# Zeroing on VectorE, and a new order of the work ahead of and inside the first experts, in a quantised transformer block

### What does this kernel compute?

```python
xn = _layernorm(x)
# experts (B=2, D=512, 3 experts, the top 2 of each batch, chosen by its first token)
modality_ratio = mean(abs(xn[:, 307:])) / (mean(abs(xn[:, :307])) + 1e-08)
gate_scores = softmax(concat([xn, modality_ratio]) @ gate_w + gate_b)
top_val, top_idx = top_k(gate_scores, 2); top_val /= sum(top_val) + 1e-08
for i in range(2):
    j = top_idx[:, 0, i]
    moe_out += top_val[..., i:i+1] * (act_j(xn @ w1[j] + b1[j]) @ w2[j] + b2[j])
# block: every W is a 4-bit code looked up in a table of 16 values, times a scale
# for 64 values; every layer has a low-rank term of rank 16 beside it
attn = (q(xn) + k(xn) + v(xn)) / 3
x1 = xn + o(attn)
s = x1 + down(silu(gate(x1)) * up(x1))     # 1,792 hidden values
out = x + s * silu(moe_out)
```

### What does the change do?

The two memsets that zero the low-rank operands move from GpSimd to VectorE. Ahead of the experts the statistics, scales and normalisations of batch 0 are interleaved anew, the two scaled identities are made later, and tile 7 is normalised behind the first weights. In pass 0 the router's products run one tile at a time, the second weight is fetched, split and finished sooner (its staging buffer trades places with that of the first weight), and the choice of gates is finished later. In pass 1 the transposes of batch 1 come one for every second tile, and the last three go into the second half. `SLOT_STEPS` is dealt anew, and each low-rank product goes to the tile just before its use.

```diff
@@ -109,7 +109,8 @@
         reg_b = sb("reg_b", [P, NST * D], F32)
         xs_first = reg_b[:, 0:HALF * D].rearrange("p (s d) -> p s d", d=D)
         wpair = reg_b[:, 4096:8192].bitcast(F16).rearrange("p (w h k f) -> p w h k f", w=2, h=2, k=KT)
-        wstage = reg_b[:, 0:4096].rearrange("p (w n) -> p w n", w=2)
+        wstages = reg_b[:, 0:4096].rearrange("p (w n) -> p w n", w=2)
+        wstage = [wstages[:, 1, :], wstages[:, 0, :]]
         x1T = reg_b[:, :].bitcast(F16).rearrange("p (h k t) -> p h k t", h=2, k=KT)
 
 
@@ -358,12 +359,12 @@
             VEC_FIRST += [(q, 1)] + after[0:1] + [(q, 2)] + after[1:2] + [(q, 3), (q, 4)] + after[2:3] + [(q, 5)]
             SCA_FIRST += [(q, e) for e in range(NTERM)] + ([(q - 1, HIGH)] if q > ATTN else [])
         MOE_TILES = 16 * 2 * B
-        SLOT_STEPS = [0, 0, 0, 4, 0, 0, 0, 0, 0, 0, 0, 2, 1, 2, 3, 2,
-                      0, 0, 1, 0, 0, 1, 3, 2, 2, 3, 4, 1, 0, 3, 3, 3,
-                      3, 0, 0, 0, 2, 3, 3, 3, 4, 4, 2, 2, 4, 4, 3, 4,
-                      2, 0, 0, 3, 2, 3, 2, 3, 4, 3, 3, 3, 3, 3, 3, 2,
-                      5, 4, 5, 4, 1,
-                      3, 3, 3, 2, 3, 3, 3, 3, 3, 2, 3, 3, 3, 3, 3, 2]
+        SLOT_STEPS = [0, 0, 0, 0, 0, 0, 0, 0, 0, 1, 1, 0, 1, 2, 2, 2,
+                      1, 1, 0, 0, 1, 3, 3, 3, 3, 3, 1, 2, 2, 3, 2, 3,
+                      1, 0, 0, 2, 3, 3, 3, 3, 0, 2, 4, 1, 4, 4, 4, 4,
+                      1, 2, 0, 2, 3, 3, 3, 3, 3, 3, 3, 3, 3, 3, 3, 3,
+                      5, 5, 4, 4, 1,
+                      3, 3, 3, 3, 3, 3, 3, 3, 3, 3, 3, 3, 3, 3, 3, 0]
         VEC_FIRST = dealt(VEC_FIRST, SLOT_STEPS)
         SCA_FIRST = followed(SCA_FIRST, VEC_FIRST)
 
@@ -371,8 +372,7 @@
         LORA_AT = {}
         lora_slot = {q: j for j, steps in enumerate(VEC_FIRST) for q, n in steps if n == LORA and has_lora(q)}
         for q, j in lora_slot.items():
-            before = lora_slot.get(q - 2 if q >= ATTN + 2 else None if q >= ATTN else q - 1 if q % 4 == 0 else q - 3, -3)
-            LORA_AT.setdefault(max(j - 2, min(before + 2, j - 1)), []).append(q)
+            LORA_AT.setdefault(j - 1, []).append(q)
 
 
 
@@ -429,7 +429,7 @@
             def load_w(j, n, w):
 
                 sp.wait_ge(w_ready[w], n + 1)
-                sp.dma_start(wstage[:, w, :].rearrange("p (k f) -> p k f", k=KT),
+                sp.dma_start(wstage[w].rearrange("p (k f) -> p k f", k=KT),
                              (w1, w2)[w][bass.ds(j, 1), :, :].rearrange("a (k p) f -> p (a k) f", p=P)).then_inc(w_in[w], 16)
 
             load_x(0)
@@ -448,13 +448,14 @@
             load_x(6)
             j = expert(0)
             load_b1(j, 0)
+            sp.wait_ge(xt_ps, 4)
+            load_w(j, 0, 1)
             sp.wait_ge(setup_done, 2)
             for p in range(4):
                 load_codes(p)
             sp.dma_start(ascl[:, :, :], attn_scales).then_inc(attn_in, 16)
+            load_scales_o(0)
             sp.wait_ge(xt_ps, HALF)
-            load_w(j, 0, 1)
-            load_scales_o(0)
             j = expert(1)
             load_w(j, 1, 0)
             load_b1(j, 1)
@@ -524,8 +525,6 @@
         def _(gp):
 
             gp.sem_inc(mix_free, 1)
-            nc.gpsimd.memset(lora[:, 0:5, :], 0.0).then_inc(lora_zero, 1)
-            nc.gpsimd.memset(stack[:, :], 0.0).then_inc(stack_zero, 1)
             gp.wait_ge(factors_hi, 2)
             gp.wait_ge(factors_lo, 2)
             for h in range(2):
@@ -595,7 +594,7 @@
 
             def w_high(w):
 
-                nc.scalar.activation(wpair[:, w, 0, :, :], wstage[:, w, :].rearrange("p (k f) -> p k f", k=KT),
+                nc.scalar.activation(wpair[:, w, 0, :, :], wstage[w].rearrange("p (k f) -> p k f", k=KT),
                                      ACT.Copy, scale=WS).then_inc(w_hi[w], 1)
 
             def exps(b):
@@ -605,15 +604,16 @@
 
             nc.scalar.activation(warm[:, :], epst[:, :], ACT.Sqrt)
             stds(0, 2)
+            absolute_raw(0)
+            absolute_raw(1)
             stds(2, 4)
-            absolute_raw(0)
             token_high(0)
-            absolute_raw(1)
+            absolute_raw(2)
             stds(4, 6)
-            absolute_raw(2)
             absolute_raw(3)
+            absolute_raw(4)
             stds(6, 8)
-            for t in range(4, HALF):
+            for t in range(5, HALF):
                 absolute_raw(t)
             for t in range(1, 4):
                 token_high(t)
@@ -675,17 +675,19 @@
                                                  bias=b1t[:, slot, f:f + 1], scale=1.0 / WS).then_inc(act_ready, 1)
                             if n == 0 and t in (1, 2):
                                 token_high(5 + t)
-                            if n == 0 and t in (3, 4):
-                                factor_high(t - 3)
-                            if n == 1 and t:
-                                token_high(HALF + t)
-                            if t == (5 if n == 0 else 1):
+                            if n == 0 and t in (4, 5):
+                                factor_high(t - 4)
+                            if n == 1 and t % 2:
+                                token_high(HALF + (t + 1) // 2)
+                            if t == (3 if n == 0 else 1):
                                 act.wait_ge(w_in[1], 16 * n + 16)
                                 w_high(1)
                             first_steps(g)
                 if n == 0:
                     exps(0)
                     stds(HALF, NST)
+                if n == 2:
+                    exps(1)
                 for s in range(8):
                     g = 16 * n + 8 + s
                     if s == 2 and n + 1 < 2 * B:
@@ -698,8 +700,8 @@
                         absolute(HALF + s, act32[:, s % ACT_BUFS, :])
                         if s == 4:
                             token_high(HALF)
-                    if n == 1 and s == 5:
-                        exps(1)
+                    if n == 1 and s in (1, 3, 5):
+                        token_high(HALF + 4 + (s + 1) // 2)
                     if slot == 0:
                         if s == 0:
                             act.wait_ge(mix_free, b + 1)
@@ -787,6 +789,8 @@
             vector.memset(epst[:, :], EPS)
             vector.memset(ones[:, :], 1.0)
             vector.memset(idx[:, :], 0).then_inc(setup_done, 2)
+            vector.memset(lora[:, 0:5, :], 0.0).then_inc(lora_zero, 1)
+            vector.memset(stack[:, :], 0.0).then_inc(stack_zero, 1)
             vec.sem_inc(usum, 3)
             vec.sem_inc(down_read, 4)
             for w in range(2):
@@ -967,7 +971,7 @@
 
             def w_low(n, w):
                 vec.wait_ge(w_hi[w], n + w)
-                vector.scalar_tensor_tensor(wpair[:, w, 1, :, :].rearrange("p k f -> p (k f)"), wstage[:, w, :], WS,
+                vector.scalar_tensor_tensor(wpair[:, w, 1, :, :].rearrange("p k f -> p (k f)"), wstage[w], WS,
                                             wpair[:, w, 0, :, :].rearrange("p k f -> p (k f)"), ALU.mult,
                                             ALU.subtract).then_inc(w_ready[w], 1)
 
@@ -977,49 +981,49 @@
                                             WS, wpair[:, 0, 0, k, :], ALU.mult,
                                             ALU.subtract).then_inc(first_w_ready if k + 1 < KT else w_ready[0], 1)
 
-            def pair(g):
-                stats(2 * g)
-                stats(2 * g + 1)
-                aggregate(2 * g, 2 * g + 2)
-
             def scales(g):
                 reciprocals(g, 2 * g, 2 * g + 2)
                 shifts(g, 2 * g, 2 * g + 2)
 
-            pair(0)
-            vec.wait_ge(eye_in, 16)
-            vector.tensor_scalar(ident3[:, :], ident[:, :], 3.0, None, ALU.mult)
-            vector.tensor_scalar(ident64[:, :], ident[:, :], WS, None, ALU.mult).then_inc(ident_ready, 1)
+            stats(0)
+            stats(1)
+            aggregate(0, 2)
+            stats(2)
             scales(0)
-            pair(1)
+            stats(3)
+            aggregate(2, 4)
+            normalise(0)
+            stats(4)
             scales(1)
-            normalise(0)
-            pair(2)
+            stats(5)
+            aggregate(4, 6)
             normalise(1)
+            stats(6)
             scales(2)
+            stats(7)
+            aggregate(6, 8)
             vec.wait_ge(router_in, 16 * 4)
             vector.tensor_scalar(gw6[:, :, 0:E], gw[:, :, :], WS, None, ALU.mult).then_inc(gw_ready, 1)
             vec.wait_ge(gw_ready, 1)
             vector.scalar_tensor_tensor(gw6[:, :, E:2 * E], gw[:, :, :], WS, gw6[:, :, 0:E], ALU.mult,
                                         ALU.subtract).then_inc(gw_ready, 1)
             token_low(0)
-            pair(3)
+            scales(3)
             normalise(2)
-            scales(3)
-            normalise(3)
             first_logits(0)
-            normalise(4)
-            normalise(5)
+            for t in range(3, 7):
+                normalise(t)
             abs_sums(0)
```

(61 more changed lines are left out.)

### What did one profiled run look like?

One profiled execution on the slowest core, in us unless ns is written; L12 is line 12 of the kernel. 1 busy time (PEld: TensorE's weight loads), 2 busy tenths in 40 slices (PEclk: granted clock), 3 DMA queues, 4 the chain that ended last, 5 costly groups with the idle time before them and its releaser, 6 DMA issues.

```text
span 737.6 us, 10822 instructions
## 1 busy us (share of the span) xinstructions
PE 698.9 (95%) x3478; PEld 327.9 (44%) x3478; DVE 543.3 (74%) x947; ACT 399.1 (54%) x656; POOL 20.9 (3%) x29
## 2 busy tenths in 40 slices
PE   1797988999999999999999999999999999999996
PEld 0443444444444444455454444444444444444443
DVE  6667567898799895777777676766857677897644
ACT  3666856589876675576476363644535451521111
POOL 4005000000000000000000000000000000000000
PEclk9998999999999999999999999999999999999999
DMA  7646003424116221122122211111011244401111
GB/s 281 223 127 151 16 11 133 153 80 126 44 58 199 72 72 57 36 66 69 59 56 58 58 57 57 28 57 58 29 58 56 83 145 158 186 0 57 57 44 71
DMA packets 31605, 62.81 MB, mean 85 GB/s; under 512 B 4896, under 2 KB 5120, under 8 KB 31136
## 3 DMA queue, kind: packets, MB, share of 16 engines
q1 hardware_dynamic: 29744, 56.44, 23.7%
q0 software_dynamic: 1824, 5.91, 2.6%
HBM read 53.24 MB, written 9.09 MB: 85 GB/s over the span
## 4 chain that ended last, share of the span: by engine, by line
PE 79%; DVE 11%; ACT 5%; issue 3%; DMA 1%; DVEq 0%; SPq 0%; ACTq 0%
PE ps L1241 25%; PE ps L1242 25%; PE ps L1243 25%; DVE suma L931 4%; ACT term L586 2%; PE ps L1253 1%; PE ps L1433 1%; DVE bst L801 1%; ACT reg_d L674 1%; DVE reg_d L1070 1%; DMA reg_b<-in_w 1%; PE ps L1295 1%; DVE reg_b L970 1%; DVE reg_a L828 1%; DVE suma L933 1%
## 5 line engine op out<-in xcount | busy, mean ns | idle before, releaser
L586 ACT ACTIVATE term<-codes,tbias 128x512 f32<-128x512 int32 x290 | 190.2, 714 | 7.1 <-DVE suma L931 6.9
L1241 PE MATMUL ps<-reg_b,reg_c 128*128 (+1 forms) x448 | 170.0, 379 | 0.0
L1243 PE MATMUL ps<-reg_b,reg_c 128*128 (+1 forms) x448 | 169.9, 379 | 0.0
L1242 PE MATMUL ps<-reg_b,reg_c 128*128 (+1 forms) x448 | 169.9, 379 | 0.0
L931 DVE SCALAR_TENSOR_TENSOR suma<-term,suma 128x512 f32<-128x512 f32 x174 | 119.5, 687 | 20.2 <-ACT term L586 16.2
L1142 DVE SCALAR_TENSOR_TENSOR reg_d<-ps,reg_d 128x512 f32<-128x512 f32 x56 | 38.6, 690 | 91.2 <-PE ps L1243 79.2
L733 ACT ACTIVATE reg_d<-reg_d 128x512 f16<-128x512 f32 x56 | 35.4, 631 | 112.8 <-DVE reg_d L1142 112.8
L1241 PE MATMUL ps<-reg_c,reg_d 128*128 128x512 f16 x224 | 85.0, 379 | 0.0
L1243 PE MATMUL ps<-reg_c,reg_d 128*128 128x512 f16 x224 | 85.0, 379 | 0.0
L1242 PE MATMUL ps<-reg_c,reg_d 128*128 128x512 f16 x224 | 85.0, 379 | 0.0
L729 ACT ACTIVATE reg_d<-ps 128x512 f32<-128x512 f32 x56 | 33.3, 594 | 76.4 <-PE ps L1243 76.4
(11 more groups left out here) (186 smaller groups left out, 890.2 us busy)
## 6 DMA issues: line engine op xcount, KB each, us to landing
codes<-in_unit_codes SPq DMA_DIRECT2D x42, 256.0 KB, 2.7
scl<-in_unit_scales SPq DMA_DIRECT2D x84, 128.0 KB, 3.0
reg_b<-in_w SPq DMA_DIRECT2D x7, 1024.0 KB, 6.7
codes<-in_attn_codes SPq DMA_DIRECT2D x16, 256.0 KB, 2.6
m_store<-reg_c POOLq DMA_DIRECT2D x2, 2048.0 KB, 8.5
reg_c<-in_w SPq DMA_DIRECT2D x4, 768.0 KB, 10.6
reg_c<-in_x SPq DMA_DIRECT2D x2, 1024.0 KB, 14.3
reg_b<-in_x SPq DMA_DIRECT2D x3, 512.0 KB, 5.9
```

The source lines that it names most:

```text
L586: nc.scalar.activation(term[:, e, :], codes_k, ACT.Relu, bias=tbias[:, ws, e:e + 1], scale=NF4_TERMS[e][0] * (WS if ws else 1.0)).then_inc ...
L1241: mm(dst, stationary(0), moving(0), start=first, stop=False)
L1242: mm(dst, stationary(0), moving(1), start=False, stop=False)
L1243: return mm(dst, stationary(1), moving(0), start=False, stop=last)
```

### What were the times without the change?

| quantity | before |
|---|---|
| time, median of 3 runs | 738.25 us (737.55 to 739.66) |
| time of the profiled execution | 739.23 us |
| its span in the profile | 737.6 us |
| TensorE (PE) busy | 698.9 us, 95% |
| VectorE (DVE) busy | 543.3 us, 74% |
| ScalarE (ACT) busy | 399.1 us, 54% |
| GpSimd (POOL) busy | 20.9 us, 3% |
| mean granted TensorE clock | 0.988 of full speed |

### What happened to the run time?

Faster: a run takes 1.1% less time than it did.

| quantity, 4 runs each | before | after |
|---|---|---|
| median, us | 738.95 (737.55 to 739.93) | 730.39 (729.33 to 731.55) |
| ratio after to before | | 0.9886, 95% interval 0.9861 to 0.9911 |
| profiled execution, its span, us | 739.23, 737.6 | 729.33, 727.7 |
| TensorE busy, mean granted clock | 698.9 us, 0.988 | 695.0 us, 0.995 |

What follows compares the result with a forecast made beforehand. From about 140 us on TensorE was taken as almost never idle, so gains could come only ahead of that; startup 0, waits -6.2, clock -3.5 and pass 1 -0.5 summed to -10.2 us, so 728.0 us, between 723.0 and 735.0.

Steps and rivals of the forecast that it cites:

- Pass 0: First expert pass: both TensorE waits, 6.2 us, should go and 3.5 us of reduced clock come back, -9.7 us.
- 4.7 us for the low half of the second weight: Pass 0: TensorE's wait should go, the second weight standing one tile sooner with logits and factor splits behind it.
- 1.5 us at the router: Pass 0: TensorE's wait for the split of tile 7 should go, the router no longer asking for all tiles at once.
- 3.5 us of reduced clock: Pass 0: most of the 2.6 and 2.4 us lost to clock 0.87 and 0.88 returns without idle gaps.
- The start: Ahead of the first expert matmul at 27.86 us: delay and gains cancel, 0, give or take 2 us.
- a delay of 5 us by the zeroing: Startup: VectorE needs 8 us for 9,472 values, ending near 9.5 us, some 5 us after the first tokens.
- 3 us from the scaled identities: Startup: the identity that took 2.90 us beside GpSimd's memset leaves this path; about 3 us come back.
- 2 us from a closer order: Startup: normalisations no longer wait behind ScalarE's evictions, tile 7 comes after the first weights; 2 us back.
- Pass 1 and later: Pass 1: fewer transposes in line may spare 0.5 us; later passes are bound by TensorE, nothing added.

### Why was the prediction right, and where two of its terms were not?

The main cause of the 8.6 us is pass 0, the first expert pass. There TensorE used to stand twice for VectorE, and ran at half its clock after each stop. The change takes both stops away: pass 0, from its first matmul to that of pass 1, took 56.4 us before and 46.4 after, 10.0 us less. The start ahead of it gives another 3.2 us. Against these 13.2 us stand 3.3 us net that are lost later (9.9 us are left at the end of the profiled span); the largest loss is 4.2 us in the second half of pass 1, where a late weight load holds TensorE up.

*Pass 0, forecast -9.7 us, measured -10.0.* The forecast added up two waits, 4.7 us for the low half of the second weight and 1.5 us at the router, and 3.5 us of reduced clock behind them. The trace after shows neither wait, and the granted clock from 40 to 60 us is 1.00 instead of 0.87. The half clock (1.2 of 2.4 GHz) is seen in the distance from one matmul to the next: 0.43 us instead of 0.22. Nine such matmuls followed the router's stop, eleven the one for the weight, and by their starts they cost 1.7 and 2.2 us, 3.9 instead of 3.5. With the router's seven tiles put back into one block, alone, a stop of 1.7 us and nine slow matmuls returned, pass 0 took 50.6 us (0.8 us of it at its start, where more matmuls ran slow than in the trace after), and the kernel 735.0 us.

For the other wait the forecast gave two reasons: the second weight is split a tile sooner, and logits and factor splits stand behind it. The first alone is not it. With the split put back to its old place alone, TensorE waited 0.5 us for it, not 4.7. With VectorE's older list put back as well (four look-up steps, the factor splits, the statistics of batch 1), the wait was 2.3 us, and pass 0 took 50.7 us. So the length of the list ahead of the split makes about half of the wait. Before, VectorE worked from 46.77 to 60.40 us without a pause, from the split of tile 3's result to the end of the weight's split:

```profile
46.77 0.69 DVE L1070 TENSOR_TENSOR reg_d<-act,reg_d 128x512 f16<-128x512 f32 x1 [4.85 <-ACT reg_d L674]
...
58.12 2.28 DVE L970 SCALAR_TENSOR_TENSOR reg_b<-reg_b 128x2048 f16<-128x2048 f32 x1
```

TensorE needed about 10.4 us for its last four tiles (48 matmuls at 0.216 us each). The logits, 1.4 us of that list, were not tried by themselves, and what makes up the rest of the 4.7 us stays open. The early place does bring something, but further on: put back, it delayed the preparation of batch 1, TensorE's wait for the absolute sums in pass 1 rose from 0.7 to 2.0 us with slow matmuls behind it, and the kernel took 734.7 us, 0.9922 of the kernel before on the same chip where the change has 0.9886. These two intervals overlap, as does that of the router's block (also 0.9922); what shows the losses is the waits and stage starts of the traces.

*The start, forecast 0, measured -3.2 us.* The forecast set a delay of 5 us by the zeroing against 3 us from the scaled identities and 2 us from a closer order. The first is the mis-sized term. The forecast charged VectorE 8 us for the zeroing, 0.85 ns for each of 9,472 float16 values. It took 4.1 us, since VectorE writes the zeros as half as many 32-bit words at the same 0.85 ns. The Trainium skill states this in "VectorE: DVE Perf Modes", section "Zero memsets can be issued as uint32 (trn2)": a memset takes a cycle per element whatever the type, so zeros over 2-byte elements are best issued as 4-byte ones. The trace agrees: 1,280 and 3,456 elements of uint32 in 1.12 and 2.94 us. The zeroing ends near 6.5 us, and what it delays, the statistics of two tiles, had slack, because the third tile lands only at 7.6 us. With the zeroing put back on GpSimd the first expert matmul came at 24.57 us against 24.62, and the time was 730.5 us against 730.4. So the move of the zeroing is worth nothing in time beside the moved identities; what it would bring with the identities in their old place was not tried.

What helps the start is that the scaled identities left the place where they ran beside GpSimd's memset. There one took 2.90 us and ended with that memset, at 9 us; moved, it takes 0.22 us. Moved alone in the kernel before, with GpSimd still zeroing, they brought the first expert matmul from 27.86 to 26.27 us, 1.6 us where 3 were forecast. The other 1.6 us are left to the closer order, by difference. The statistics took 0.69 us each beside GpSimd's memset and without it. "SBUF — State Buffer" of the Trainium skill, section "Who interferes with whom", has both: VectorE's two-port modes, which a tensor_scalar can enter, shut out GpSimd or are shut out by it for a whole instruction, while an instruction with one SBUF input outside these modes is not touched. The two durations here agree; which mode the identity ran in, no row shows.

*Pass 1 and later, forecast -0.5 us, measured +3.3 net.* This step failed. It looked at the transposes, and did not follow ScalarE's list and the queue of loads. The transposes were indeed worth something: the first half of pass 1 took 3.2 us less, as three of its seven went to the second half and a wait of 2.0 us ahead of one of them is gone. But the lead was 16.4 us when the second half of pass 1 began, and 12.3 when it ended: that half took 31.2 us instead of 27.0. The first weight of pass 2 is issued behind a load of weight codes whose buffer comes free only when the look-up steps get there, and so only at 102.5 us. ScalarE stood 5.2 us for it. Before, ScalarE stood longer for the same load, 6.3 us, but TensorE waited only 2.4 us, with eight slow matmuls behind; the router's last seven tiles had by then been done in one block, at 119.6 us:

```profile
119.60 1.55 PE L1262 MATMUL ps<-gw,reg_a 128*128 128x6 f16 x56
...
124.74 1.91 ACT L598 ACTIVATE reg_b<-reg_b 128x2048 f16<-128x2048 f32 x1 [6.25 <-DMA reg_b<-in_w]
...
128.73 0.38 PE L1278 MATMUL ps<-reg_f 128*128 128x512 f16 x1 [2.38 <-DVE reg_e L963]
```

The change put the last three transposes into this half and spread five router tiles through it, one at a time, so that TensorE needs split tokens from ScalarE and VectorE just while these stand: it waits 1.7 and 3.7 us, and nine matmuls at half the clock follow. With the one load issued ahead of two loads of codes, at 89.1 us, and nothing else moved, the half took 24.6 us, the kernel 723.8 us, and the profiled span ended 6.8 us sooner than with the change. That the lateness of the load is the cause is thereby shown; what the transposes and router tiles would cost in their old places was not tried.

Another wait of 2.1 us, of a low-rank product for VectorE's merged sum, stands in pass 3. It was 0.3 us before, and accounts for the step of the lead from 12.3 to 10.5 us; its cause was not followed.

So the sum, -10.2 us, came out near the measured -8.6 (-9.9 in the two traces) in part by luck, because two wrong terms nearly cancel: 3.2 us more from the start, 3.8 us less behind pass 0.

### What carries over to other kernels?

The wait of a tuned pipeline can be set by the whole list that an engine must work through ahead of the awaited instruction: compare its length, without pauses, with the time that the waiting engine's remaining work takes, before crediting the place of one instruction. When a stage is made to depend on another engine's results tile by tile, look for what that engine itself will stand for at that time, the queue of loads included; a late load that cost little before can then stop everyone. And where an instruction takes many times what its size asks for, see which other engine's instruction ends together with it.

### What was not expected of the hardware?

A float16 memset of zero took half the time on VectorE that the count of its values at GpSimd's 0.85 ns would give, because it was issued on 32-bit words; on GpSimd it stayed on float16 (6,912 in 5.86 us). And a stop of TensorE does not always bring the half clock: a wait of 3.7 us was followed by six to twelve slow matmuls wherever it occurred, and the router's stop of 1.5 us in pass 0 by nine, but of the waits of 2.1 us at the same place in pass 3 one was (with the later split of the second weight) and four were not (with the change as it is, with GpSimd zeroing, with the older list of VectorE, and with the earlier load), so about 1.7 us of a run's time hang on it.
